# Building attention's query and key stacks by on-chip transfers instead of selection matmuls

### Which function is being tuned?

```python
band = (j > i) | (i - j > WINDOW)                  # WINDOW = 128
h = layer_norm(x, ln1_w, ln1_b)                    # (32, 512, 256)
q, k, v = h @ Wq + bq, h @ Wk + bk, h @ Wv + bv    # 16 heads of 16
scores = einsum('blhd,bmhd->bhlm', q, k) * scale + bias
ctx = einsum('bhlm,bmhd->blhd', softmax(scores), v)
x = x + ctx @ Wo + bo
h2 = layer_norm(x, ln2_w, ln2_b)
x = x + gelu(h2 @ W1 + b1) @ W2 + b2
# then: a routed 256 x 256 matrix for each position, one of 8
```

### Which lines change?

- `stacks`, its sixteen products for a sequence (two matmuls each), their copies out of PSUM and the selection matrices are gone.
- The query projection is rounded twice, each time with the other head of each pair masked to zero (`parity`), which makes `q_h`, `q_l` with a middle dimension of 2; the query bias comes in by one more matmul for each half of the heads. The keys are rounded once.
- The SP queue then copies 32-row blocks (a pair's features) of these into `q_pad` and `k_stack`: six transfers for a pair, 3 x 128 KB and 3 x 64 KB.
- The row maximum: instead of adding a mask to 256 scores and reducing them, `copy_predicated` folds the one half of the band over the other (the two are complementary), and a `tensor_reduce` takes the maximum of 129.
- y has no buffer of its own any more; it is written over x2, so `after_attention` waits until the sequence before has been stored.
- Order: the value projection is split around the context transposes, the second half of q and k is projected before the first scores, statistics of the next input come after head 9 (before: head 5), the zeroing of the scratch slots before the maxima's transfers.

```diff
-            def stacks(b, p):
...
-                for i in range(2):
...
-                    bank = select_bank[p // 4][(2 * p + i) % 4]
-                    h, l = (("sel_qh", "sel_ql"), ("sel_kh", "sel_kl"))[i]
-                    mm(bank[:, :], sel[h][:, p % 4, :], qk_h[:, i, :], start=True, stop=False)
-                    mm(bank[:, :], sel[l][:, p % 4, :], qk_l[:, i, :], start=False, stop=True)\
-                        .then_inc(sel_ready, 1)
@@ SP queue
+            def stack(b, p):
+
+                g, rows = p // 4, slice(BLOCK * (p % 4), BLOCK * (p % 4) + BLOCK)
+                until(sp, qkl_done, b, 3 * g + 3)
+                for c in range(3):
+                    at_rows = slice(BLOCK * c, BLOCK * c + BLOCK)
+                    q_part = (q_h, q_l)[Q_STACK[c] == "lo"]
+                    k_part = (k_h, k_l)[K_STACK[c] == "lo"]
+                    sp.dma_start(q_pad[at_rows, p, :, :].bitcast(F32), q_part[rows, g, :, :].bitcast(F32))\
+                        .then_inc(stacked[p], 16)
+                    sp.dma_start(k_stack[at_rows, p, :].bitcast(F32), k_part[rows, g, :].bitcast(F32))\
+                        .then_inc(stacked[p], 16)
@@ ScalarE: qk_hi
+                until(act, qk_ready, b, 2 * g + 1)
+                for par in range(2):
+
+                    nc.scalar.activation(q_h[:, g, par, :], ffn_bank[0][:, :], ACT.Copy,
+                                         scale=parity[:, par:par + 1]).then_inc(qkh_done, 1)
+                until(act, qk_ready, b, 2 * g + 2)
+                nc.scalar.activation(k_h[:, g, :], ffn_bank[1][:, :], ACT.Identity,
+                                     bias=qkv_bias[:, 2 + g:3 + g]).then_inc(qkh_done, 1)
@@ VectorE: head_max
-                for t in range(NT):
-                    bank = score_bank[2 * (h % 2) + t // 2]
-                    c0 = 2 * P * (t % 2)
-                    lo = P if t == 0 else 0
-                    block_ = bank[:, c0 + lo:c0 + 2 * P]
-                    last = nc.vector.tensor_tensor_reduce(
-                        out=block_, in0=block_, in1=mask[:, lo:2 * P],
-                        scale=1.0, scalar=LOWEST, op0=ALU.add, op1=ALU.max, accum_out=row_max[:, t, h:h + 1])
+                if h in NO_KEYS:
+
+                    nc.vector.memset(score_bank[2 * (h % 2)][:, 0:P], MASKED).then_inc(no_keys, 1)
+                    until(dve, no_keys, b, NO_KEYS.index(h) + 1)
+                    apart(dve, "DVE")
+                for u in range(2):
+                    keys = score_bank[2 * (h % 2) + u][:, :].rearrange("p (t k) -> p t k", t=2)
+
+                    nc.vector.copy_predicated(keys[:, :, 0:P - 1],
+                                              wraps[:, 0:P - 1].unsqueeze(1).broadcast_to([P, 2, P - 1]),
+                                              keys[:, :, P + 1:2 * P]).then_inc(merged, 1)
+                for u in range(2):
+                    keys = score_bank[2 * (h % 2) + u][:, :].rearrange("p (t k) -> p t k", t=2)
+                    until(dve, merged, b, 2 * h + u + 1)
+                    last = nc.vector.tensor_reduce(row_max[:, 2 * u:2 * u + 2, h], keys[:, :, 0:P + 1], AX_X, ALU.max)
@@ TensorE: iteration
                 if b is not None:
-                    project_v(b)
+                    project_v(b, 0)
                 if c is not None:
                     context_transposes(c)
                 if b is not None:
-                    stacks(b, 0)
-                    stacks(b, 1)
-                for u in range(2):
-                    if c is not None:
-                        project_out(c, u)
-                    if b is not None:
-                        stacks(b, 2 + u)
+                    project_v(b, 1)
+                if c is not None:
+                    project_out(c, 0)
+                    project_out(c, 1)
...
-                    scores(b, 0, c)
-                    scores(b, 1, c)
                     project_qk(b, 1)
-                    scores(b, 2, c)
+                    for h in range(3):
+                        scores(b, h, c)
                 if c is not None:
                     n2_transposes(c)
                 if b is not None:
-                    for p in range(4, NPAIR):
-                        stacks(b, p)
+                    scores(b, 3, c)
                 for m in range(NM):
                     if c is not None:
                         up(c, m, b)
                     if b is not None:
-                        scores(b, 3 + m, c)
+                        scores(b, 4 + m, c)
```

More of the change, by code:

```diff
@@ L43 @@
 VW = HD + 1
-MAX_AT = 6
-SCORES_AT = ((0, 0), (0, 1), (0, 2), (0, 3), (1, 0))
-STATS_AT = 5
+MAX_AT = 5
+SCORES_AT = ((0, 0), (0, 1), (0, 2), (0, 3))
+STATS_AT = 9
+NO_KEYS = (0, 1)
 DOWN_AT = (0, 0, 1, 2, 2, 4, 6, 7)
-ACT_K = (4,)
 SLOTS = 4
@@ L63 @@
 K_STACK = ("hi", "hi", "lo")
-MAX_ROW = 3 * HD
+BLOCK = 2 * HD
+MAX_ROW = 3 * BLOCK
 def shape_constants():
@@ L72, in shape_constants @@
     q, k = r[:, None], r[None, :]
[L73 to L87, removed]
+    parts["wraps"] = (k < q).astype(np.float32)
+    parts["parity"] = np.stack([(r // HD) % 2 == 0, (r // HD) % 2 == 1], 1)
     parts["before"] = (q < k).astype(np.float32)
@@ L125, in build @@
         input_bank = score_bank[0:2]
-        select_bank = [score_bank[0:2] + ffn_bank, ffn_bank + score_bank[2:4]]
         ident = sb("ident", [P, P])
-        mask = sb("mask", [P, 2 * P])
-        sel = {n: sb(n, [P, NPAIR // KD, P], F32R) for n in ("sel_qh", "sel_ql", "sel_kh", "sel_kl")}
-        minus_one_rows = sb("minus_one_rows", [P, 1])
+        wraps = sb("wraps", [P, P], U32)
+        parity = sb("parity", [P, 2])
+        q_bias_rows = sb("q_bias_rows", [P, KD, P], F32R)
         wqkv_h = sb("wqkv_h", [P, KD, 3 * D], F32R)
@@ L155, in build @@
         nT_l = sb("nT_l", [P, KD, L], F32R)
[L156 to L157 removed]
+        q_h = sb("q_h", [P, KD, 2, L], F32R)
+        q_l = sb("q_l", [P, KD, 2, L], F32R)
+        k_h = sb("k_h", [P, KD, L], F32R)
+        k_l = sb("k_l", [P, KD, L], F32R)
         q_pad = sb("q_pad", [P, NPAIR, 2, L], F32R)
@@ L233, in build @@
         qk_ready = counted("qk_ready", 4)
-        qkh_done = counted("qkh_done", 4)
-        qkl_done = counted("qkl_done", 4)
+        qkh_done = counted("qkh_done", 6)
+        qkl_done = counted("qkl_done", 6)
         v_ready = counted("v_ready", 2)
         v_done = counted("v_done", 2)
[L238 to L241, removed]
+        stacked = [counted(f"stacked{p}", 16 * 6) for p in range(NPAIR)]
         s_ready = counted("s_ready", NH)
         max_done = counted("max_done", NH)
+        no_keys = counted("no_keys", 2)
+        merged = counted("merged", 2 * NH)
         parts_done = counted("parts_done", 2)
@@ L246, in build @@
         maxT_done = counted("maxT_done", 2)
-        max_rows = [counted(f"max_rows{i}", 64) for i in range(2)]
+        max_rows = [counted(f"max_rows{i}", 32) for i in range(2)]
         sT_ready = counted("sT_ready", NPAIR * NT)
@@ L277, in build @@
         bn1_step = counted("bn1_step", NT)
-        maxhi_step = counted("maxhi_step", 4)
+        maxhi_step = counted("maxhi_step", 2)
         scale1_step = counted("scale1_step", 1)
@@ L400, in _, with attention @@
             sp.dma_start(ident[:, :], consts[:, at["ident"][0]:at["ident"][1]]).then_inc(loaded, 16)
[L402 to L406, removed]
+            def stack(b, p):
[9 more added lines that the diff above has]
+                        .then_inc(stacked[p], 16)
+            def attention(b, ahead, stored=None):
+                for p in range(NPAIR):
+                    if p == 2 and stored is not None:
+                        finish(stored)
+                    if p == 6 and ahead:
+                        until(sp, x_used, b, 1)
+                        sp.dma_start(x_in[:, :, :], x_rows[b + 1]).then_inc(x_loaded, 16)
+                    stack(b, p)
+                if stored is not None:
+                    zero_slots(b - 1)
                 for half in range(2):
                     until(sp, maxT_done, b, half + 1)
[L410 to L417, removed]
+                    for part in range(2):
+                        row = MAX_ROW + part
+                        sp.dma_start(q_pad[row:row + 1, 4 * half:4 * half + 4, :, :].bitcast(F32),
+                                     maxT[8 * part:8 * part + 8, :]).then_inc(max_rows[half], 16)
             def zero_slots(b):
@@ L422, in zero_slots, with finish @@
                 sp.dma_start(batch_slots[b, 0:nslots], zero_row.broadcast_to([nslots, D])).then_inc(slots_zeroed, 16)
-            def finish(c, more):
+            def finish(c):
                 until(sp, y_stored, c, 16 * NT)
[L426 to L430, removed]
+                sp.sem_inc(x2_free, 1)
+            sp.sem_inc(x2_free, LEAD)
             attention(0, True)
             zero_slots(0)
[L433 to L437, removed]
+            attention(1, True)
+            with sp.Fori(2, NB - 1) as b:
```

(72 more changed lines are left out.)

120 lines of the change are left out of this document (35 added, 85 removed).

### Where does the old version spend its time?

One profiled execution on the slowest core, in us unless ns is written; L12 is line 12 of the kernel. 1 busy time (PEld: TensorE's weight loads), 2 busy tenths in 40 slices (PEclk: granted clock), 3 DMA queues, 4 the chain that ended last, 5 costly groups with the idle time before them and its releaser, 6 DMA issues.

```text
span 2719.0 us, 54976 instructions
## 1 busy us (share of the span) xinstructions
PE 2571.6 (95%) x16704; PEld 2042.6 (75%) x16705; DVE 1648.6 (61%) x6722; ACT 1419.0 (52%) x2584; POOL 1346.7 (50%) x1812
## 2 busy tenths in 40 slices
PE   4899999999999999999999999999999999995998
PEld 4577777777877777777777777777777778774776
DVE  4566666556566666665566666666665565652564
ACT  0455555555555555555555555555555555542654
POOL 2344455554455544455454455444555544551576
PEclk9899999999999999999999999999999999997999
DMA  3000110000110110000001100010100010102553
GB/s 90 14 10 25 25 24 25 24 25 17 25 23 18 18 23 25 24 25 24 24 17 24 25 20 19 19 25 25 24 25 24 25 17 25 24 12 82 178 186 111
DMA packets 75831, 95.93 MB, mean 35 GB/s; under 512 B 10515, under 2 KB 66195, under 8 KB 75667
## 3 DMA queue, kind: packets, MB, share of 16 engines
q1 hardware_dynamic: 63124, 61.95, 9.8%
q0 software_dynamic: 12672, 33.58, 3.4%
HBM read 59.84 MB, written 52.43 MB: 41 GB/s over the span
## 4 chain that ended last, share of the span: by engine, by line
PE 71%; DVE 14%; issue 7%; POOL 3%; DMA 2%; ACT 2%; SPq 1%; POOLq 0%; DVEq 0%; ACTq 0%
PE ffn_bank L1175 18%; PE ffn_bank L1330 16%; PE score_bank L1347 8%; PE score_bank L1289 7%; DVE score_bank L964 6%; PE mix_bank L1363 6%; PE score_bank L1175 4%; DVE row_max L964 2%; PE score_bank L1197 2%; POOL probs L575 2%; DVE k_stack L953 1%; PE score_bank L1268 1%; PE score_bank L1269 1%; PE ffn_bank L1268 1%; PE ffn_bank L1269 1%
## 5 line engine op out<-in xcount | busy, mean ns | idle before, releaser
L575 POOL TENSOR_SCALAR_AFFINE_SELECT probs<-probs 128x768 f32<-128x768 f32 (+1 forms) x768 | 517.1, 711 | 536.4 <-ACT probs L689 536.4
L964 DVE CUSTOM_DVE_ANT_0 score_bank<-score_bank,mask 128x256 f32<-128x256 f32 (+1 forms) x2048 | 724.4, 424 | 78.4 <-PE score_bank L1289 78.0
L689 ACT ACTIVATE probs<-score_bank 128x512 f32<-128x512 f32 (+1 forms) x1024 | 463.9, 568 | 378.1 <-PE score_bank L1347 378.1
L1330 PE MATMUL ffn_bank<-w,hidden 128*128 128x256 f32 x2048 | 497.9, 379 | 0.8 <-ACT hidden L672 0.8
L1330 PEld LDWEIGHTS ffn_bank<-w,hidden 128*128 128x128 f32 x2048 | 363.5, 190 | 41.4 <-ACT hidden L672 1.2
L995 DVE COPY ctxT<-mix_bank 128x512 f32<-128x512 f32 x128 | 88.5, 691 | 458.5 <-PE mix_bank L1363 458.5
L1289 PEld LDWEIGHTS score_bank<-k_stack,q_pad 128*128 128x128 f32 x2048 | 294.2, 192 | 91.9 <-DVE row_max L964 65.2
L1289 PE MATMUL score_bank<-k_stack,q_pad 128*128 128x256 f32 (+1 forms) x2048 | 341.6, 292 | 18.5 <-DVE row_max L964 16.5
L1347 PE MATMUL score_bank<-q_pad,k_stack 128*128 128x512 f32 (+1 forms) x1024 | 302.3, 416 | 0.8 <-DVE row_max L964 0.4
L672 ACT ACTIVATE hidden<-ffn_bank,b_col 128x512 f32<-128x512 f32 x256 | 176.2, 688 | 238.1 <-PE ffn_bank L1175 237.7
L964 DVE DVE_READ_ACCUMULATOR2_ANT row_max<- 128x1 f32 x2048 | 282.0, 138 | 0.0
(11 more groups left out here) (208 smaller groups left out, 4760.2 us busy)
## 6 DMA issues: line engine op xcount, KB each, us to landing
attended<-shape_constants SPq DMA_DIRECT2D x32, 544.0 KB, 10.1
x_in<-in_L_attn_x SPq DMA_DIRECT2D x32, 512.0 KB, 3.5
hidden<-attended SPq DMA_DIRECT2D x18, 512.0 KB, 4.0
q_pad<-maxT SPq DMA_DIRECT2D x256, 8.0 KB
ctxT<-attended SPq DMA_DIRECT2D x8, 512.0 KB, 4.3
attended<-y,y_rows POOLq DMA_INDIRECT x128, 2.4
x_in<-attended SPq DMA_DIRECT2D x4, 512.0 KB, 4.0
probs<-attended SPq DMA_DIRECT2D x4, 512.0 KB, 4.2
```

The source lines that it names most:

```text
L575: done = nc.gpsimd.affine_select(out=part, in_=part, compare_op=ALU.is_ge, fill=0.0, base=0 if sign == 1 else WINDOW - P, pattern=[[0, n], ...
L689: nc.scalar.activation(probs[:, p % 4, 4 * P * kc:4 * P * kc + n], score_bank[kc][:, 0:n], ACT.Exp, scale=SCALE).then_inc(exp_done, 1)
L964: last = nc.vector.tensor_tensor_reduce(out=block_, in0=block_, in1=mask[:, lo:2 * P], scale=1.0, scalar=LOWEST, op0=ALU.add, op1=ALU.max, ...
L1330: last = mm(ffn_bank[t // 2][:, D * (t % 2):D * (t % 2) + D], hidden[:, m, P * t:P * t + P], w2[:, m, :], start=m == 0, stop=m == NM - 1)
```

### How long did it take before?

| | |
|---|---|
| time, median of 3 runs (lowest, highest) | 2723.55 us (2721.64, 2724.47) |
| profiled execution: its time, its span | 2720.79 us, 2719.0 us |
| busy share of the span: PE, DVE, ACT, POOL | 95%, 61%, 52%, 50% |
| chain that ended last: PE, DVE, issue, POOL, DMA | 71%, 14%, 7%, 3%, 2% |
| one iteration of the loop (first matmul of `up`, 1200.71 to 1275.15) | 74.4 us |
| in these 74.4 us busy: PE, DVE, ACT, POOL; DMA share | 72.98, 46.92, 40.56, 37.59 us; 0.07 |
| last stretch (2446 to 2719 us) | the last iteration's end and the routed layer |

### What happened to the run time?

The kernel needs nearly the same time, 0.45% more.

| | before | changed |
|---|---|---|
| time, median (lowest, highest) of 5 runs each | 2723.55 us (2721.64, 2726.02) | 2735.93 us (2734.66, 2737.04) |
| ratio to before, 95% interval | | 1.0045 (1.0031 to 1.006) |
| profiled execution: its time, its span | 2720.79 us, 2719.0 us | 2737.04 us, 2735.3 us |
| busy share PE, DVE, ACT, POOL | 95%, 61%, 52%, 50% | 89%, 55%, 42%, 49% |
| granted TensorE clock, whole span; 500 to 2100 us | 0.986; 1.00 | 0.926; 0.93 |

The change made the kernel slower by 0.45%. The mean iteration is the distance from the first to the last mean of the second norm (148.7 to 2453.4 us before, 145.1 to 2469.1 us after) over 31 iterations. All engines have less to do, and the iteration is 0.62 us longer.

A forecast was written before the change was run, and what follows sets the result against it. TensorE sets the pace, busy 72.98 of a 74.4 us iteration. A 1.6 us gain less 0.5 gives 1.1, up to 2.5 if holes close better; 1.7 taken times 31 is 53 us, so 2670 us, range 2600 to 2735.

The forecast's parts named there:

- The selection matmuls are 7.5 us of TensorE in each iteration, most of which turns into waiting: TensorE: 32 selection matmuls 0.24 us apart go; most of the saving was expected to become waiting in a latency chain.
- the net 7.0 us: TensorE per iteration: 7.5 us of selection matmuls less 0.5 for two bias matmuls; fully counted, 217 us over 31 iterations.
- The chain to the first up projection takes 24.6 us: First projection to first up-projection matmul: 26.2 us before, about 24.6 after, a gain of 1.6 us an iteration.
- The transfers are off the path: 4.6 MB an iteration: a pair's 576 KB come faster than two heads are consumed, with some 10 us of other work first.
- The next stage takes 25.6 us, and I give back 0.5 there: Up projections to transposed scores, shared by TensorE and VectorE: 25.6 us before, 0.5 us lost because the statistics stand late.
- Four operations of some 256 elements cost about 1.55 us for a head's maximum: VectorE: a head's maximum goes from 1.35 us to about 1.55, estimated from 0.38 us for 256 elements.
- The way to a slower kernel that the prediction named: PSUM predicated copies at 0.55 us, not 0.38: 1.9 us a head, iteration 1.5 us longer, 2770 us; slower overall had 0.16.
- Order of the stages: Chain to the up projections: three roundings, not two, before context normalisation; second q/k roundings and three maxima before normalised rows.

### Why was the prediction wrong?

It foresaw 2670 us, with 2600 to 2735 as the range, and the time was 2735.93 us: 0.9 us outside, and slower than before where it said faster. The measured cause is in two parts, which hang together. A signal that lets VectorE write x2 (the attention output plus its input, in whose buffer the sequence's final output now lies too until it is stored) came behind twelve transfer issues on the SP queue. VectorE's work after x2 holds TensorE, which stood idle for 3.76 us in a typical iteration; behind this hole its granted clock was 0.52 for 9.8 us. With the signal moved ahead of the transfers the kernel took 2670.57 us in place of 2735.93; with the signal left where it is and only idle matmuls put into that hole, 2681.12 us; with the early signal and idle matmuls in both holes (the second, 1.02 us, stands in front of the up projections), 2630.13 us, 3.3% faster than before.

- **"The selection matmuls are 7.5 us of TensorE in each iteration, most of which turns into waiting": right.** The removed work was real, and it did turn into waiting. With the early signal, filled holes and full clock the mean iteration is 71.53 us against 74.35 before, 2.8 us less, and it contains 16 idle matmuls at 0.235 us, 3.8 us. So, as an estimate, of the net 7.0 us about 2.8 were gained there and 3.8 are holes that only filler covers: one while VectorE goes through x2, statistics, roundings of q and k and the first head's maximum, one until the normalised rows are rounded.
- **"The chain to the first up projection takes 24.6 us": near in size, for wrong reasons.** The changed kernel took 25.1 us in the mean, with the early signal 24.1. The forecast listed the statistics straight behind the output projection and had no term for a wait between them. That step failed: x2 started 1.74 us later than the output projection allowed, at the signal. The full diff showed both halves, a new wait in `after_attention` and, on the SP queue, the signal behind two pairs' transfers. Nor did it have a term for the clock. That the number comes near is luck. At full clock the stretch took 24.65 us with the late signal and 23.70 with the early one, so the rest of the chain was put about 0.9 us too long, and the wait that was left out made up for it.
- **"The transfers are off the path": wrong, and this is the main failed step.** It was argued from bytes and landing times (512 KB in 3.5 us), and these held: 128 KB landed in 2.4 us, and TensorE's waits for a stack are 14.2 us of the whole run. What counted was the queue's time for issuing, 0.63 us each, at 64 and at 128 KB alike; 12 of them are 7.6 us in front of the signal, 48 are 30 us of each iteration. With six issues in front of the signal the kernel took 2672.23 us, as with none: these 3.8 us fit before the output projection is ready. Behind twelve, 1.74 us stick out. The forecast priced what the transfers deliver and not what waits behind them in the queue's program.
- **"The next stage takes 25.6 us, and I give back 0.5 there": wrong by the clock.** It took 27.24 us. The sum priced each matmul at full clock. In the changed kernel the granted clock was 0.52 for 9.8 us behind the hole of 3.76 us, which covers the transposes of the normed rows and the first one and a half up projections (six matmuls of the first took 2.72 us, not 1.39). Filling the hole brought 1.77 us an iteration back; filling what stayed open after the early signal, 1.48 us. In an iteration of the kernel with the early signal in which the clock was back in time, the same stage took 25.05 us, half a microsecond less than before, which is about the four matmuls of the fourth head that moved ahead of it; so the 0.5 given back were not lost there.
- **"Four operations of some 256 elements cost about 1.55 us for a head's maximum": nearly right, a little high.** From the first copy of one head to that of the next it was 1.33 us where nothing is waited for, against 1.35 before; the two heads that need a memset first, the first and second, take 1.76 and 1.64 us. So the folded maximum saves VectorE next to nothing, and for those two it costs 0.7 us; the first one's 0.4 lies in the chain in front of the long hole's end. The way to a slower kernel that the prediction named, predicated copies of 0.55 us, did not happen: they follow each other at 0.33 us.
- **Order of the stages.** That three roundings and three maxima now stand before the normalised rows was named as the loss. Putting the first two heads' scores and the first maximum back in front of the second projection and its roundings made it worse. With the late signal it took 2776.58 us, since the projection then waits behind x2. With the early signal it took 2684.77 against 2670.57 us: the up projections start 0.47 us sooner after the first projection, but at the low clock in every iteration. So this order is not what made the kernel slower; the other changes of order were not tried singly. Not tried either was to transpose and round the normalised rows before the third head's scores and maximum. In the changed kernel that would win little: VectorE idled 0.36 us for ScalarE before that rounding, and the normalised rows were finished at 1275.60, just when the long hole ended. With the early signal and filled holes they were finished 1.0 us before TensorE went on.

Where the time went, by the mean iteration: 74.35 us before, 74.97 after. Early signal, then filler: less 1.96, less 1.48. Filler first: less 1.77, then 1.67 for the early signal and the filler of the second hole. The two overlap: the early signal alone took the iterations whose up projections begin at the low clock from 31 to 15. The early signal alone gives 2670.57 us, and the forecast was 2670; this too is luck, since that kernel still ran at the low clock behind its hole in every iteration, which the forecast did not price.

### What carries over to other kernels?

When matmuls are replaced by transfers, price the queue that issues them as an engine of its own: count issues times the measured time of one, and look at what signals and waits stand behind them in its program, above all a release that another engine waits for. And when work is taken off TensorE, ask whether it filled a hole: a hole of some microseconds can cost the clock as well, so the removed work has to be followed by shorter chains, or the matmuls after the hole cost nearly twice as much (0.86 us for two in place of 0.46 here). A few idle matmuls in the hole show within one run how much of a loss is the clock.

### What was not expected?

- More matmuls made the kernel faster: 14 useless ones in each iteration brought 54.8 us, and 16 on top of the early signal 40.4 us.
- An SBUF-to-SBUF transfer of 32 rows held the SP queue for 0.63 us, at 64 KB and at 128 KB alike; after the 512 KB load the next issue started 0.46 us later.
- Transfers at a DMA share of 0.90 did not slow matmuls down: distances at full clock were the same as before.
- With holes left open the times scattered more: 2666.46 to 2680.54 us and 2667.30 to 2673.76 us in two kernels with the early signal, 2629.89 to 2630.83 us with the holes filled. That the clock falls at different places in different executions would explain it, but only one execution of each was traced, so this isn't shown.
